# Attention A: one burst of mixes with two heads side by side, softmax normalised after the mix, query and mix splitting moved between engines

**Profiler page.** The page is one execution under the profiler, slowest core; times in us unless marked ns, Lnnn a source line. Parts: engine busy times, 40 slices in busy tenths (PEclk is TensorE's granted clock), DMA queues, the critical chain, the costliest instruction groups (busy, mean ns, idle before and its releaser), DMA issues. The chain is left out here.

```text
span 1717.3 us, 29230 instructions
## 1 busy us (share of the span) xinstructions
PE 1638.6 (95%) x9656; PEld 1370.5 (80%) x9656; DVE 1195.2 (70%) x2766; ACT 945.4 (55%) x2300; POOL 619.6 (36%) x479
## 2 busy tenths in 40 slices
PE   6799999999988999997899999999999998999998
PEld 4577777777767888886789888888888886888887
DVE  6488888888897555557576777777677688655555
ACT  3577777777754333332676676666677664233332
POOL 3555555555530000001565565565565450000000
PEclk9799999999999999999899999999999999999999
DMA  2100000000001001001000000000000001000001
GB/s 90 37 16 15 15 15 0 15 15 15 1 1 62 19 19 37 0 0 51 5 20 13 19 6 19 6 20 23 6 19 6 0 1 33 24 19 19 18 1 49
DMA packets 10634, 32.21 MB, mean 19 GB/s; under 512 B 1088, under 2 KB 5184, under 8 KB 10560
## 3 DMA queue, kind: packets, MB, share of 16 engines
q1 hardware_dynamic: 10560, 31.28, 5.5%
HBM read 29.18 MB, written 2.10 MB: 18 GB/s over the span
## 5 line engine op out<-in xcount | busy, mean ns | idle before, releaser
L378 POOL TENSOR_TENSOR ab_swapped<-ab_swapped,const 128x512 f32<-128x512 f32 x128 | 168.9, 1319 | 237.2 <-ACT ab_swapped L373 236.9
L1404 ACT ACTIVATE f_silu<-ps 128x512 f32<-128x512 f32 x128 | 76.3, 598 | 283.0 <-PE ps L116 283.0
L1514 DVE TENSOR_TENSOR f_hidden<-ps,f_silu 128x512 f32<-128x512 f32 x128 | 87.7, 690 | 202.0 <-PE ps L116 202.0
L114 PE MATMUL ps<-xh,f_wl 128*128 128x512 f32 x512 | 203.2, 397 | 1.5 <-DVE f_hidden L1514 1.5
L115 PE MATMUL ps<-xl,f_wh 128*128 128x512 f32 x512 | 202.8, 396 | 0.0
L116 PE MATMUL ps<-xh,f_wh 128*128 128x512 f32 x512 | 202.6, 396 | 0.0
L1233 POOL TENSOR_TENSOR ab_qk<-ab_qk,ab_swapped 128x512 f32<-128x512 f32 x128 | 173.9, 1359 | 10.0
L378 DVE TENSOR_TENSOR ab_qk<-ps,const 128x512 f32<-128x512 f32 x128 | 88.1, 689 | 110.5 <-PE ps L116 110.5
L701 DVE TENSOR_SCALAR aa_probs<-aa_probs,aa_inv 128x256 f32<-128x256 f32 x256 | 157.2, 656 | 4.5
L1025 ACT ACTIVATE ab_probs<-ab_probs,ab_negmax 128x128 f32<-128x128 f32 (+1 forms) x256 | 114.5, 449 | 77.3 <-DVE ab_negmax L1123 76.5
L114 PE MATMUL ps<-f_wh,f_hl 128*128 128x256 f32 x512 | 144.4, 282 | 3.3 <-DVE x L1530 3.3
(11 more groups left out here) (186 smaller groups left out, 4817.6 us busy)
## 6 DMA issues: line engine op xcount, KB each, us to landing
f_stage<-wf_in SPq DMA_DIRECT2D x16, 768.0 KB, 4.2
b_stage<-wb_qkv_in SPq DMA_DIRECT2D x8, 768.0 KB, 4.2
a_stage<-wa_in SPq DMA_DIRECT2D x8, 608.0 KB, 3.8
x<-x_in SPq DMA_DIRECT2D x4, 512.0 KB, 7.6
bo_stage<-wb_out_in SPq DMA_DIRECT2D x8, 256.0 KB, 2.5
out<-x SPq DMA_DIRECT2D x4, 512.0 KB, 2.9
const<-const_in SPq DMA_DIRECT2D x1, 704.0 KB, 5.9
open_small_in<-small_weights SPq DMA_DIRECT2D x1, 392.0 KB, 7.4
```

The source lines that it names most:

```text
L114: nc.tensor.matmul(out, ll, rh, start=start, stop=False)
L378: return engine.tensor_tensor(by_batch(out), by_batch(src), table(c, rows, col), ALU.mult)
L1514: nc.vector.tensor_tensor(hidden[:, m, :], UP(m), silu[:, m, :], ALU.mult).then_inc(hid_done, 1)
```

**Old kernel.**

| | before |
|---|---|
| time, median of 3 | 1718.75 us |
| time of the profiled execution | 1719.37 us |
| its span | 1717.3 us |
| PE (TensorE) busy | 1638.6 us (95%) |
| DVE (VectorE) busy | 1195.2 us (70%) |
| ACT (ScalarE) busy | 945.4 us (55%) |
| POOL (GpSimd) busy | 619.6 us (36%) |
| granted TensorE clock, mean | 0.982 |

**Task.**

```python
q = (x @ q_a_w.T @ q_b_w.T).reshape(B, S, H, 128).transpose(0, 2, 1, 3)
q_pass, q_rot = q[..., :64], q[..., 64:]
ckv = x @ kv_a_w.T
k_pass_c, k_rot = ckv[..., :64], ckv[..., 64:]
kvb = (k_pass_c @ kv_b_w.T).reshape(B, S, H, 64 + 128).transpose(0, 2, 1, 3)
k_pass, v = kvb[..., :64], kvb[..., 64:]
q_rot, k_rot = apply_rope(q_rot), apply_rope(k_rot)      # x0*cos - x1*sin, x1*cos + x0*sin
scores = einsum('bhqd,bhkd->bhqk', concat(q_pass, q_rot), concat(k_pass, k_rot))
out = einsum('bhqk,bhkd->bhqd', softmax(scores), v)
x = x + out.transpose(0, 2, 1, 3).reshape(B, S, H * 128) @ o_w.T
```

**Modification.**

- The slot's pairs are ordered by batch and then head. The mixes of a slot are no longer done one pair a step but in one burst at the end of the slot's last step, with the two heads alternating, over the 4 transposed probability tiles of the slot (`probsT` grows from 2 to 4 tiles).
- The probabilities are no longer scaled. After the slot's last exponentials VectorE inverts the 8 row sums, GpSimd widens them to 128 x 4 x 128, TensorE transposes them (`turn_inverse`, 4 transposes a slot), ScalarE copies them out, and VectorE multiplies the mix by them (`normalise`). Transposes go to two PSUM banks in turn; the mix has one bank.
- Both projections for two slots ahead come in steps 0 and 1 (before: steps 1 and 3).
- VectorE does the sine products from PSUM, in two operations on 32 rows; GpSimd subtracts, rounds the upper part of the queries (before ScalarE) and computes the lower parts of the queries and, new, of the mix. ScalarE's swaps go. GpSimd's loop is unrolled.
- The weights of the next head pair arrive in two transfers, and the folding of the query weights is a step or two earlier on ScalarE and VectorE.

```diff
@@ -409,27 +409,30 @@
         raw = sb("raw", [P, 2, G])
         qh, ql = sb("qh", [P, 2, 2, G], F32R), sb("ql", [P, 2, 2, G], F32R)
         swapped = sb("swapped", [P, 2, G])
-        negmax, total, inv = (sb(n, [P, PAIRS, 2]) for n in ("negmax", "total", "inv"))
+        negmax, total, inv = sb("negmax", [P, PAIRS, 2]), sb("total", [P, 2, TG, 2]), sb("inv", [P, TG, 2])
         probs = sb("probs", [P, PAIRS, 2, T])
-        probsT = sb("probsT", [P, 2, 2, T])
+        probsT = sb("probsT", [P, PAIRS, 2, T])
+        wide, spread, mixed = sb("wide", [P, TG, 2, KVR]), sb("spread", [P, G]), sb("mixed", [P, G])
...
         S = lambda j: c.ps[:, j % 2, :]
-        TURN = c.ps[:, 2, :]
+        TURN = lambda u: c.ps[:, 2 + 4 * (u % 2), :]
         PROJ = lambda h: c.ps[:, 3 + h, :]
-        MIX = lambda s: c.ps[:, 5 + s % 2, :]
+        MIX = c.ps[:, 5, :]
         OUT = c.ps[:, 7, :]
...
+        turn_no = lambda it, s, j: (it * NG + s) * (PAIRS + 1) + j
+        batch_head = lambda j: (j // 2, j % 2)
...
             fetch(sp, ahead)
-            with sp.Fori(1, HP) as it:
+            sp.dma_start(stage[:, 0:A_V], weights[1][:, 0:A_V]).then_inc(stage_in, 16)
+            sp.wait_ge(wo_ready, 1)
+            sp.dma_start(stage[:, A_V:], weights[1][:, A_V:]).then_inc(outputs_in, 16)
+            with sp.Fori(2, HP) as it:
+
+                sp.wait_ge(fold_lo, 2 * it - 2)
+                sp.dma_start(stage[:, 0:A_V], weights[bass.ds(it, 1)].squeeze(0)[:, 0:A_V]).then_inc(stage_in, 16)
 
                 sp.wait_ge(wo_ready, it)
-                sp.dma_start(stage[:], weights[bass.ds(it, 1)].squeeze(0)).then_inc(stage_in, 16)
+                sp.dma_start(stage[:, A_V:], weights[bass.ds(it, 1)].squeeze(0)[:, A_V:]).then_inc(outputs_in, 16)
...
             def scores(it, s, j):
                 g = pair_no(it, s, j)
-                h, b = j // 2, j % 2
+                b, h = batch_head(j)
                 if b == 0:
 
                     pe.wait_ge(q_lo, 2 * slot_no(it, s) + h + 1)
...
             def turn(it, s, j):
-                g = pair_no(it, s, j)
-
-                pe.wait_ge(scaled, g + 1)
-                after(pe, probsT_done, g)
+                u = turn_no(it, s, j)
+
+                pe.wait_ge(exp_done, pair_no(it, s, j) + 1)
+                after(pe, taken, u - 1)
+                out = TURN(s + j)
                 for q in range(2):
                     for k in range(2):
-                        ins = nc.tensor.transpose(TURN[:, k * T + q * P:k * T + (q + 1) * P], probs[:, j, q, k * P:(k + 1) * P], c.ident)
+                        ins = nc.tensor.transpose(out[:, k * T + q * P:k * T + (q + 1) * P], probs[:, j, q, k * P:(k + 1) * P], c.ident)
                 ins.then_inc(turned, 1)
 
-            def mix(it, s, j):
-                g = pair_no(it, s, j)
-                h, b = j // 2, j % 2
-
-                pe.wait_ge(probsT_done, g + 1)
-                if j == 0:
-
-                    after(pe, mix_lo, slot_no(it, s) - 1)
-                for k in range(2):
-                    ins = nc.tensor.matmul(MIX(s)[64 * h:64 * h + 64, b * T:(b + 1) * T], a.values[:, s * TG + b * 2 + k, :], probsT[:, j % 2, k, :], start=(k == 0), stop=(k == 1))
+            def turn_inverse(it, s):
+                n = slot_no(it, s)
+
+                pe.wait_ge(wide_done, n + 1)
+                after(pe, taken, turn_no(it, s, PAIRS) - 1)
+                out = TURN(s + PAIRS)
+                for t in range(TG):
+                    ins = nc.tensor.transpose(out[:, t * P:(t + 1) * P], wide[:, t].rearrange("p h d -> p (h d)"), c.ident)
+                ins.then_inc(turned, 1)
+
+            def mix(it, s):
+                n = slot_no(it, s)
+
+                pe.wait_ge(taken, turn_no(it, s, PAIRS - 1) + 1)
+                after(pe, mixed_done, n)
+                for b in range(2):
+                    for k in range(2):
+                        for h in range(2):
+                            ins = nc.tensor.matmul(MIX[64 * h:64 * h + 64, b * T:(b + 1) * T], a.values[:, s * TG + b * 2 + k, :], probsT[:, 2 * b + h, k, :], start=(k == 0), stop=(k == 1))
                 ins.then_inc(pv_done, 1)
...
 
             def step(it, s, j):
                 first, last = it == 0 if isinstance(it, int) else False, it == HP - 1 if isinstance(it, int) else False
-                if not (last and s == NG - 1 and j >= 2):
+                ahead = not (last and s == NG - 1 and j >= 2)
+                if ahead and j < PAIRS - 1:
                     scores(*moved(it, s, j, 2))
                 turn(it, s, j)
-                if not (first and s == 0 and j == 0):
-                    mix(*moved(it, s, j, -1))
+                if ahead and j == PAIRS - 1:
+                    scores(*moved(it, s, j, 2))
+                if j in (0, 1) and not (last and s >= NG - 2):
+                    project(*moved(it, s, 0, 2 * PAIRS)[:2], j)
                 if j == 0 and not (first and s <= 1):
                     output(*moved(it, s, 0, -2 * PAIRS)[:2], 1)
                 if j == 2 and not (first and s == 0):
                     output(*moved(it, s, 0, -PAIRS)[:2], 0)
-                if j in (1, 3) and not (last and s >= NG - 2):
-                    project(*moved(it, s, 0, 2 * PAIRS)[:2], j // 2)
-                if s == 1 and j == 3 and not last:
-                    fold_query(it + 1, 0)
-                if s == 2 and j == 1 and not last:
-                    fold_query(it + 1, 1)
+                if s == 1 and j >= 2 and not last:
+                    fold_query(it + 1, j - 2)
                 if s == 1 and j == 1:
                     fold_output(it)
+                if j == PAIRS - 1:
+                    mix(it, s)
...
             head_pair(HP - 1)
-            mix(*LAST)
             output(HP - 1, NG - 2, 1)
             norm_turn(nc, c, norm, pe, 1, norm_banks)
...
-            def swap(it, s, h):
-                m = 2 * slot_no(it, s) + h
-
-                act.wait_ge(rope_read, m + 1)
-                after(act, rotated, m - 1)
-                swap_a(nc, PROJ(h), swapped[:, h, :]).then_inc(swap_done, 1)
-
-            def query_hi(it, s, h):
-                n = slot_no(it, s)
-                act.wait_ge(rotated, 2 * n + h + 1)
-
-                after(act, scores_ready, PAIRS * (n - 2) + 2 * h + 2)
-                nc.scalar.copy(qh[:, s % 2, h, :], raw[:, h, :]).then_inc(q_hi, 1)
-
             def exps(it, s, j):
-                g = pair_no(it, s, j)
-
-                act.wait_ge(maxed, g + 1)
-                after(act, turned, g - PAIRS + 1)
+                n, (b, h) = slot_no(it, s), batch_head(j)
+
+                act.wait_ge(maxed, pair_no(it, s, j) + 1)
+                if not (isinstance(n, int) and n == 0):
+
+                    act.wait_ge(turned, turn_no(it, s, j) - PAIRS)
+                after(act, inv_done, n - 1)
                 for q in range(2):
-                    ins = nc.scalar.activation(probs[:, j, q, :], S(j)[:, q * T:(q + 1) * T], ACT.Exp, bias=negmax[:, j, q:q + 1], accum_out=total[:, j, q:q + 1])
+                    ins = nc.scalar.activation(probs[:, j, q, :], S(j)[:, q * T:(q + 1) * T], ACT.Exp, bias=negmax[:, j, q:q + 1], accum_out=total[:, s % 2, 2 * b + q, h:h + 1])
                 ins.then_inc(exp_done, 1)
 
             def take_turned(it, s, j):
-                g = pair_no(it, s, j)
-
-                act.wait_ge(turned, g + 1)
-                after(act, pv_done, g - 1)
-                nc.scalar.copy(probsT[:, j % 2].rearrange("p k t -> p (k t)"), TURN).then_inc(probsT_done, 1)
+                act.wait_ge(turned, turn_no(it, s, j) + 1)
+
+                after(act, pv_done, slot_no(it, s))
+                nc.scalar.copy(probsT[:, j].rearrange("p k t -> p (k t)"), TURN(s + j)).then_inc(taken, 1)
+
+            def take_inverse(it, s):
+                act.wait_ge(turned, turn_no(it, s, PAIRS) + 1)
+
+                after(act, mixed_done, slot_no(it, s))
+                nc.scalar.copy(spread[:], TURN(s + PAIRS)).then_inc(taken, 1)
...
-                act.wait_ge(pv_done, PAIRS * (n + 1))
+                act.wait_ge(mixed_done, n + 1)
                 after(act, out_ready, 2 * (n - 1))
-                nc.scalar.copy(mh[:, s % 2, :], MIX(s)).then_inc(mix_hi, 1)
+                nc.scalar.copy(mh[:, s % 2, :], mixed[:]).then_inc(mix_hi, 1)
...
                 take_turned(it, s, j)
-                if s == 2 and j in (0, 2) and not last:
-                    fold_query(it + 1, j // 2)
-                if j == 1 and not (first and s == 0):
-                    mixed_hi(*moved(it, s, 0, -PAIRS)[:2])
-                if j == 2 and not (last and s == NG - 1):
-                    query_hi(*moved(it, s, 0, PAIRS)[:2], 1)
                 if not (last and s == NG - 1 and j >= 2):
                     exps(*moved(it, s, j, 2))
-                if j == 0 and not (last and s == NG - 1):
-                    query_hi(*moved(it, s, 0, PAIRS)[:2], 0)
```

(160 more changed lines are left out.)

**Effect.** Run time went down by 2.3%.

The changed kernel takes 1679.20 us (median of 4 runs, 1678.52 to 1681.03) against 1718.89 us before (4 runs, 1717.61 to 1719.79): ratio 0.9769, 95% interval 0.9756 to 0.9781, 39.7 us faster.

The account below looks back on a forecast made before the run. TensorE was taken to bound the kernel: 1719 us, less 39 us in 32 slots, plus 15 us given back (7, 5 and 3), about 1694 us. Predicted were 1693 us, 1676 to 1712 with 8 in 10.

Parts of the forecast that it names:

- That TensorE bounds the stage: In us 300 to 350 of the kernel before, TensorE is busy 49.91 of 50 us, VectorE 42, ScalarE 36, GpSimd 28.
- Side by side mixes cost 0.55 us a pair: In the slot's burst, a pair costs about 0.55 us, so mixes take 2.2 us a slot in place of 4.04.
- A gain of 1.2 us a slot, 39 us: TensorE's net gain in 32 slots: mixes 1.85 us less; four transposes 0.53 and a type change about 0.1 us more.
- 7 us given back by the folded query weights: Cast behind the slot's last copy, wanted by the projection one step later: estimated 1 us in each of 7 head pairs.
- 5 us at the start: First slots wait for both heads' queries on GpSimd, one operation after the other at 1.28 us each: about 5 us.
- 3 us for the last mix: At the end, the last mix has the inverse's chain behind it, giving back 3 us.
- GpSimd with 10.3 us a slot: Eight GpSimd operations of 1.28 us a slot, 10.3 of some 12.6 us; about 2 us of slack for its deliveries.
- Slower as the burst doesn't overlap, 1754 us: Mixes stay at 4.04 us a slot, with transposes, changes and stalls on top: 20 + 15 us; slower had chance 0.08.
- Work taken off VectorE and ScalarE "not on the path": In the slots, what VectorE and ScalarE lose was not on the path but makes room; no time was credited.

**Why the time came out near the forecast, and which steps missed.**

The main cause: TensorE bounds attention A, and with the mixes of two heads side by side, on the two halves of its columns, it does the same mixes in 1.88 us a slot in place of 4.04 us, 2.16 x 32 = 69 us less. With the inverse's transposes put between the two heads' mixes, the same matmuls took 3.74 us a slot, and the kernel took 1737.3 us: the order of the same work separates 1679.2 from 1737.3 us, 58 us, more than the whole 39.7 us gained. The forecast was 1693 us in a range of 1676 to 1712. The direction and the mechanism held, but not the sizes: TensorE's work fell by 75 us where 39 were forecast, and waits, start and end gave back 34 + 0.8 + 0.6, some 35 us, where 15 were forecast. Both were too small, by 36 and by 20 us, and offset each other in part. That is luck: with the gain alone put right the forecast would have been 1657 us, outside its range. The sum itself, 1719 - 39 + 15, is 1695 us; no step accounts for the 2 us down to 1693.

- **That TensorE bounds the stage: right.** It was idle for 2.0 of 437.2 us before.
- **Side by side mixes cost 0.55 us a pair: the right step, somewhat large.** The price came from the fold of the output weights, the one place in the old trace where two neighbours wrote rows 0 to 63 and 64 to 127 (0.59 us for a lone pair). In the burst a pair took 1.88 / 4 = 0.47 us. The Trainium skill, TensorEngine Tiling (Array Packing), Key Properties, says that tiles, parts of TensorE's array as its two halves of 64 columns here, operate independently and can load weights and multiply in parallel; the runs agree, with 1.88 us alternating against 3.74 us. With the heads in sequence, a burst took 2.79 us, so two mixes' worth of overlap was left although they didn't alternate.
- **A gain of 1.2 us a slot, 39 us: the term that was mis-sized.** Measured were 75 us of TensorE's busy time, 2.3 us a slot. The forecast charged each set of four transposes its old 0.53 us, also the new one. That price held only where a mix came next: followed by fp32r products four transposes took 0.35 us, and the inverse's took 0.41 us. In 32 slots the four old sets give 23 us, the new one 4 us, and the cheaper mixes 10 us, together about the 36 us that the forecast was short of. The Trainium skill, in the same section of TensorEngine Tiling (Array Packing), says that a change of tiling mode drains the engine; the order of the work moved that change from every step to once a slot, and the trace fits this (0.53 us ahead of a mix on 64 columns, 0.35 us ahead of a full-width product, 0.59 us between two mixes), though no run varied it alone, and the type of the next product changed with it.
- **7 us given back by the folded query weights: mis-sized too.** The mechanism was named rightly, a cast and a subtraction that come one step too late, but it was counted as 1 us a head pair and measured 17.5 us in all, 2.5 us each. The first head's wait is 0.50 us, the second's 2.03 us. The second chain (a cast on ScalarE, two subtractions on VectorE) starts behind step 0's other work. Its cast is done at 248.5 us of the trace, but VectorE has the sine products ahead of it until 249.7 us, and then its last subtraction takes 1.31 us, as an operation of GpSimd runs from 249.8 to 251.1 us. The same subtraction took 0.28 us in the kernel before, so the two engines' collision is 1.03 of the 2.03 us, 7 us in all 7 head pairs. The forecast had no term for it, and no run took it out alone. With the casts, and the second head's subtractions with them, moved a step ahead the kernel took 1658.8 us, 20.5 us less. That is more than the 17.5 us of waits: a product that waits also loses its overlap with the transposes ahead of it, 0.25 us each time in 14 waits.
- **Waits that the forecast's sum did not have.** The burst waited 10.3 us in all for ScalarE's copy of the last transposed probabilities, since all mixes now hang on the last copy, and the fold of the output weights 5.7 us for its bank. Together with the casts 33.5 us, nearly all of the 35.6 us that TensorE was idle in this stretch.
- **5 us at the start: too large.** The first slot's work began 0.8 us later. GpSimd's cast, one of the three operations in a row there, took 0.61 us, not 1.28 us. TensorE waited 2.4 us for them, but the kernel before waited 3.0 us for ScalarE's swap there, which is gone. A part is luck: in us 60 to 66 the granted clock was 0.72 of full speed, before it was 0.50.
- **3 us for the last mix: too large.** From the last transposes of the attention to the first product of the expert layer the kernel before takes 14.8 us and the changed one 15.4 us.
- **GpSimd with 10.3 us a slot: too large, on the safe side.** Three of its eight operations have one input and take 0.61 us; measured were 8.1 us a slot. It never held TensorE up directly in a steady slot, but its operations slowed VectorE's, as told above.
- **Slower as the burst doesn't overlap, 1754 us: did not happen, but was a real branch.** Made to happen by the transposes between the heads, it gave 1737.3 us, slower than before.
- **Work taken off VectorE and ScalarE "not on the path": true for the kernel before, not for the one after.** With the side-by-side mixes alone, and the scaling and the rotation left where they were, the kernel took 1695.8 us, 23.0 of the 39.7 us. TensorE's busy time in the 32 slots fell by 63 us, but it then sat idle for 41.7 us: its shorter slot ran into GpSimd's lower part of the queries (17.9 us in 300) and VectorE's scaled probabilities (9.3 us). A query cast a step earlier, besides, left it at 1698.9 us. The rest of the change took another 12 us off TensorE's work and brought the idle time to 35.6 us, 17.5 us of which are the new wait for the folded weights. Which of its parts did this was not tested.

**What to carry to other kernels.**

Two matmuls with 64 output rows each belong next to one another when they write different halves of PSUM's rows, and nothing of full width may stand between them: with the same instructions, order alone was worth 58 us here. When the bounding engine loses a sixth of its work, recount every chain that was "in time", by the step in which its result is wanted, behind all that stands ahead of it on its engine; nearly half of such a gain (34 of 75 us here) can go into waits, and half of that was mended by moving a few lines. Look there also for operations of VectorE and GpSimd that newly fall together. A price read from a timeline holds for what follows it as well: take it from a place where the same kind of operation follows.

**What the runs showed of the hardware.**

- Matmuls on the two halves of the columns overlap even when one half's four stand behind the other's four: 2.79 us, against 3.74 us with transposes in between and 1.88 us alternating. Around the change of head five matmul records were open at once, at the start and at the end of the burst two; the ends of the records are modelled.
- Four 128x128 fp32 transposes cost 0.53 us ahead of a mix on 64 columns, 0.35 us ahead of an fp32r product of full width.
- Four transposes started 0.36 us ahead of the projection behind them, though their records last 0.60 us; behind a wait that overlap is gone. Without 14 waits of 17.5 us in all, TensorE's busy time fell by 3.5 us besides.
- GpSimd's cast or copy of 128x512 took 0.61 us, its two-input operations 1.28 us, even with 64 partitions.
- Two fp32 scalings of 128x256 in SBUF on VectorE took 0.62 us with GpSimd idle, and 1.66 us with an operation of GpSimd in the middle. The Trainium skill, SBUF — State Buffer, "SBUF: two separate sides", tells of a port pair that GpSimd shares with certain forms of VectorE's operations as an exclusive lock, held for a whole instruction; the timeline agrees, as the scalings ended 0.16 us behind GpSimd's operation.
- A subtraction of 128x128 with both inputs in SBUF took VectorE 0.28 us alone, and 1.31 us beside an operation of GpSimd, which it ended 0.15 us behind.
